# x with pads and the output laid out dense in DRAM, by chunks and pairs of chunks

### What does this kernel compute?

```python
f = sigmoid(x @ W_f.T + b_f); i = sigmoid(x @ W_i.T + b_i)
s = f + i + 1e-8
f_norm, i_norm = f / s, i / s
info = i_norm * (x @ W_h.T + b_h)
log_cum = cumsum(log(f_norm + 1e-8), axis=time)
scaling = exp(log_cum[last] - padded(log_cum)[:-1])     # product of f_norm from this step to the end
hidden = cumsum(scaling * info, axis=time) + exp(log_cum) * cond
return x + hidden
```

### What was edited?

The four chunks of group 0 get a DRAM tensor of their own, `x_first`, in which a chunk's 128 rows of 516 floats follow one another. `x_rows` and `out` are laid out by group and by pair of chunks: the 128 rows of 1032 floats of a pair follow one another, where before a partition's row held all four chunks. A transfer of a pair is then one stretch of DRAM; the store of a single unit writes every other row of 516 floats of its pair. The host lays out the inputs and puts the output back in order. The transfers keep their engines, sizes and order.

```diff
-def build(nc, x, x_rows, w_gates, w_cand, bias_in, cond_in, out, out_last):
+def build(nc, x_first, x, x_rows, w_gates, w_cand, bias_in, cond_in, out, out_last):
...
-                sp.dma_start(out[g, :, 2 * q : 2 * q + 2, :], state[:, k % 2, :, :]).then_inc(base_stored[k], 16)
+                sp.dma_start(out[g, q], state[:, k % 2, :, :]).then_inc(base_stored[k], 16)
...
-                sp.dma_start(x_tile[:, c, :], x_rows[0, :, c, :]).then_inc(first_x_loaded[c], 16)
+                sp.dma_start(x_tile[:, c, :], x_first[c]).then_inc(first_x_loaded[c], 16)
...
-                    second_x(i), flat(x_rows[1, :, 2 * i : 2 * i + 2, :])
+                    second_x(i), x_rows[1, i]
...
-                    sp.dma_start(out[g, :, h, :], info_of(u // 2)[:, u % 2, :]).then_inc(whole_stored[n], 16)
+                    sp.dma_start(out[g, h // 2, :, h % 2, :], info_of(u // 2)[:, u % 2, :]).then_inc(whole_stored[n], 16)
...
-                    state[:, k % 2, :, :], x_rows[g, :, 2 * q : 2 * q + 2, :], accum_op=ALU.add
+                    flat(state[:, k % 2, :, :]), x_rows[g, q], accum_op=ALU.add
...
-                    out[g, :, 2 * q : 2 * q + 2, :], info_of(k), accum_op=ALU.add
+                    out[g, q], info_of(k), accum_op=ALU.add
...
-                    out[g, :, h, :], info_of(k)[:, j, :], accum_op=ALU.add
+                    out[g, h // 2, :, h % 2, :], info_of(k)[:, j, :], accum_op=ALU.add
...
+        dram("x_first", (KC, P, ROW)),
         dram("x", (LATE_W, P, KC * TOK)),
-        dram("x_rows", (GROUPS, P, KC, ROW)),
+        dram("x_rows", (GROUPS, GROUP_PAIRS, P, 2 * ROW)),
...
-        dram("out", (GROUPS, P, HC, ROW), "ExternalOutput"),
+        dram("out", (GROUPS, GROUP_PAIRS, P, 2, ROW), "ExternalOutput"),
...
     rows = np.pad(xs, [(0, 0)] * 5 + [(1, 0)]).reshape(CORES, GROUPS, P, KC, ROW)
+
+    first = np.ascontiguousarray(rows[:, 0].transpose(0, 2, 1, 3))
+    rows = rows.reshape(CORES, GROUPS, P, GROUP_PAIRS, 2 * ROW).transpose(0, 1, 3, 2, 4)
+    rows = np.ascontiguousarray(rows)
```

More of the change, by code:

```diff
@@ L835 @@
         {
-            "x_dram": late[k], "x_rows_dram": rows[k], "w_gates_dram": gates, "w_cand_dram": cand,
+            "x_first_dram": first[k], "x_dram": late[k], "x_rows_dram": rows[k], "w_gates_dram": gates, "w_cand_dram": cand,
             "bias_dram": bias, "cond_dram": conds[k],
@@ L843 @@
     lasts = np.stack([r.results[k]["out_last_dram"] for k in range(CORES)])
-    outs = outs.reshape(CORES, GROUPS, P, HC, GB, PAD)[..., 1:].copy()
+    outs = outs.transpose(0, 1, 3, 2, 4, 5).reshape(CORES, GROUPS, P, HC, GB, PAD)[..., 1:].copy()
     outs[:, -1, :, -1] = lasts.reshape(CORES, 2, P, 2, TIME).transpose(0, 2, 1, 3, 4).reshape(CORES, P, GB, TIME)
```

### What did one profiled run look like?

How to read it: one execution, slowest core, us unless ns; L and a number is a source line. 1 busy time by engine, 2 the same in 40 slices (tenths; PEclk the granted TensorE clock), 3 DMA queues, 4 the chain that set the end, 5 groups by cost and what they waited for, 6 DMA issues and landing times.

```text
span 142.5 us, 1920 instructions; the slowest of 8 cores (141.2 to 142.5 us)
## 1 busy us (share of the span) xinstructions
PE 135.6 (95%) x586; PEld 109.1 (77%) x586; DVE 118.0 (83%) x106; ACT 85.3 (60%) x96; POOL 25.4 (18%) x40
## 2 busy tenths in 40 slices
PE   6998999999999999999999999999999999999960
PEld 2385888888888888888888888888888888888840
DVE  0517956699799699799899879879999999999894
ACT  3218669999999999987969859858711320000000
POOL 7100041006015025022040030020022202242000
PEclk9999999999999999999999999999999999999999
DMA  3999917995999998999518237317008989999923
GB/s 66 232 204 342 318 35 241 262 338 92 164 204 234 165 230 184 184 213 234 151 66 141 100 70 139 148 9 141 7 0 132 166 82 86 160 137 160 188 90 140
DMA packets 7066, 22.29 MB, mean 156 GB/s; under 512 B 1040, under 2 KB 1552, under 8 KB 6288
## 3 DMA queue, kind: packets, MB, share of 16 engines
q0 software_dynamic: 3024, 13.69, 53.7%
q1 hardware_dynamic: 4032, 8.48, 18.3%
HBM read 14.77 MB, written 7.40 MB: 156 GB/s over the span
## 4 chain that ended last, share of the span: by engine, by line
PE 86%; DMA 6%; DVE 2%; issue 2%; SPq 1%; ACT 1%; DVEq 1%; ACTq 0%
PE logits L772 27%; PE logits L770 27%; PE logits L771 27%; PE logits L731 6%; DMA x_tile<-x_rows_dram 6%; DVE retain L589 1%; DVE retain L635 1%; DVEq L59 0%; ACT wg_high L381 0%; ACT x_high L358 0%; DVE x_tile L635 0%; SPq L231 0%; SPq L241 0%; SPq L242 0%; SPq L239 0%
## 5 line engine op out<-in xcount | busy, mean ns | idle before, releaser
L770 PE MATMUL logits<-x_high,wg_high 128*128 128x512 f32 x108 | 42.0, 389 | 0.0
L771 PE MATMUL logits<-x_low,wg_high 128*128 128x512 f32 x108 | 42.0, 389 | 0.0
L772 PE MATMUL logits<-x_high,wg_low 128*128 128x512 f32 x108 | 42.0, 389 | 0.0
L770 PE MATMUL logits<-x_high,wc_high 128*128 128x512 f32 x64 | 24.9, 389 | 0.0
L771 PE MATMUL logits<-x_low,wc_high 128*128 128x512 f32 x64 | 24.9, 389 | 0.0
L772 PE MATMUL logits<-x_high,wc_low 128*128 128x512 f32 x64 | 24.9, 389 | 0.0
L772 PEld LDWEIGHTS logits<-x_high,wg_low 128*128 128x128 f32 x108 | 20.3, 188 | 4.2
L771 PEld LDWEIGHTS logits<-x_low,wg_high 128*128 128x128 f32 x108 | 20.3, 188 | 4.2
L770 PEld LDWEIGHTS logits<-x_high,wg_high 128*128 128x128 f32 x108 | 20.3, 188 | 4.1
L543 DVE TENSOR_TENSOR_SCAN state<-retain,start_at 128x1032 f32<-128x1032 f32 x8 | 18.5, 2307 | 2.9 <-ACT retain L406 2.9
L553 DVE TENSOR_TENSOR_SCAN total<-retain,ones_at 128x516 f32<-128x516 f32 x16 | 19.4, 1215 | 0.0
(11 more groups left out here) (59 smaller groups left out, 161.8 us busy)
## 6 DMA issues: line engine op xcount, KB each, us to landing
state<-x_rows_dram POOLq DMA_DIRECT2D x8, 516.0 KB, 6.6
out_dram<-state SPq DMA_DIRECT2D x6, 516.0 KB, 5.0
x_high<-x_dram POOLq DMA_DIRECT2D x2, 1024.0 KB, 9.1
x_low<-x_dram POOLq DMA_DIRECT2D x2, 1024.0 KB, 10.8
weight<-w_gates_dram SPq DMA_DIRECT2D x7, 256.0 KB, 7.2
out_dram<-state POOLq DMA_DIRECT2D x3, 516.0 KB, 7.0
x_tile<-x_rows_dram SPq DMA_DIRECT2D x4, 258.0 KB, 8.1
state<-x_rows_dram SPq DMA_DIRECT2D x2, 516.0 KB, 7.5
```

The costliest lines, as they stand in the source:

```text
L770: nc.tensor.matmul(bank[:, :], high, xh, start=c == 0, stop=False)
L771: nc.tensor.matmul(bank[:, :], high, xl, start=False, stop=False)
L772: done = nc.tensor.matmul(bank[:, :], low, xh, start=False, stop=c == KC - 1)
```

### How long did it take before?

| | before |
|---|---|
| median of 3 runs | 146.07 us (146.03 to 147.21) |
| the profiled execution | 144.12 us, span of its slowest core 142.5 us |
| spans of the 8 cores | 141.2 to 142.5 us |
| TensorE busy | 135.6 us (95%), granted clock 1.000 on this core |
| VectorE, ScalarE, GpSimd busy | 118.0, 85.3, 25.4 us |
| DMA | 7066 packets, 22.29 MB |
| GpSimd's queue (q0), SyncE's queue (q1) | 53.7% and 18.3% of the DMA engines' span |
| chain that ended last | PE 86%, DMA 6%, DVE 2%, issue 2% |

### Faster or slower?

New time over old: 0.9905, so faster.

| | before | after |
|---|---|---|
| median of 19 runs each | 145.40 us (144.27 to 147.21) | 143.96 us (143.34 to 145.37) |
| ratio | | 0.9905, 95% interval 0.9882 to 0.9928 |
| the profiled execution | 144.12 us | 144.39 us |
| span of its slowest core | 142.5 us | 142.2 us |
| spans of its 8 cores | 141.2 to 142.5 us | 141.2 to 142.2 us |

The kernel became 0.95% faster. The three runs of before that were known when the prediction was made (146.07 us) lay high; over 19 runs the median is 145.40 us. The two profiled executions differ by less than the medians do, and the other way: the one of before is among its fastest. So the answer had to come from many executions, of which the spans of all cores are known, and from single cores of the traces.

The account below looks back on a forecast made before the run. The prediction took TensorE's chain, 86% of the span, as the bound; of at most 1.0 us (0.7 at the second chunk, perhaps 0.3 at the first) it expected about a quarter: 146.07 - 0.3 = 145.8 us, range 144.7 to 147.0.

Parts of the forecast that it names:

- its wait at the second chunk: TensorE's first stage: 0.7 us wait for the second chunk of x, which TensorE could take if it landed sooner.
- The place: Transfers ahead of TensorE: the only place a DRAM layout can act, in the trace the second chunk of x.
- transfers of the second half: Base loads, stores and sums into DRAM: claimed to end nobody's wait on the chain.
- two rows: Early loads: dense 256 KB weight chunks land in 7.2 us, gapped 258 KB x chunks in 8.1 us.
- bandwidth shared with the weights: First loads: bandwidth shared with weight loads, rather than gaps, seems to set the pace; about a quarter of the gain expected.
- the 1.0 us that it allowed: Start of TensorE's work: at most 1.0 us, from 0.7 us at the second chunk and perhaps 0.3 us at the first.
- the other side that the prediction named: First chunks: packed rows come a tenth slower, TensorE starts 0.8 to 1.6 us later, about 147.5 us; slower by over 1%: 0.15.
- about 0.3 was forecast: Whole kernel: expected gain of 0.3 us, 146.07 to 145.8 us, about a quarter of the at most 1.0 us.
- a late first chunk: TensorE's wait behind the first chunk of x: 0.3 us, of which perhaps 0.3 us gained if it comes sooner.
- within 1%: Whole kernel: time changes by no more than 1% either way, chance 0.70.
- the stated range: Whole kernel: forecast time between 144.7 and 147.0 us.

### Why was the prediction wrong in its size and right in its place?

**The main cause.** The first four chunks of x, laid out dense, land sooner, and TensorE's first stage of 60 matmuls, the only place where it waits for data, ends sooner on the slowest of the eight cores: its wait at the second chunk falls away, and fewer cores keep long matmuls, at the lower level of TensorE's clock, up to about 10 us. With the first chunks made dense alone the kernel took 143.93 us, 0.9938 of before (0.9911 to 0.9965), the same time as with the whole change (143.96 us; 0.9905, 0.9882 to 0.9928; the intervals overlap). With the pairs and the output made dense and the first chunks left gapped, in a tensor of their own, it was 0.9980 (0.9951 to 1.0010). Over all traced cores in which the chunk was issued in its usual place:

| | gapped first chunks, 48 cores | dense, 32 cores |
|---|---|---|
| first chunks, issue to landing, mean | 7.4 us | 6.4 us |
| first chunk there after 4.8 us | 12 cores | 0 |
| split of the second chunk starts, mean | 9.70 us | 8.97 us |
| split of the second chunk starts after 10 us | 15 cores | 1 |
| TensorE idle by over 0.05 us within its first stage | 17 cores | 1 |
| weight chunks, issue to landing, mean | 7.8 us | 8.0 us |
| pairs of group 1, issue to landing, mean | 8.1 us | 9.7 us |

**The place was right.** The prediction held that a layout can act only ahead of TensorE, at the first two chunks, and that transfers of the second half end no wait on the chain. Through the second stage TensorE takes 114.01 us on the slowest cores of both kernels, and the dense pairs alone changed nothing that can be measured.

**The step that failed: how much of the landing time is the gaps.** The prediction read two rows, 7.2 us for dense weight chunks and 8.1 us for gapped x chunks, held that bandwidth shared with the weights sets the pace rather than gaps, and took a quarter of the 1.0 us that it allowed. The two rows are those of one core, and the weights were no measure of what dense rows give: in the mean over the eight cores of the same trace the gapped chunks landed in 7.3 us and the weights in 7.6. Made dense, the x chunks fell further below the weights: 5.4 us against 7.6 on the slowest core after, 6.4 against 8.0 in the mean over 32 cores. So the other side that the prediction named, dense rows landing a tenth slower, did not come either. On the slowest traced cores the second stage began 0.80 us sooner, about the 0.7 us that TensorE had waited at the second chunk. Executions of the kernel before in which no core's span was above 143.25 us took 144.58 us in the median (29 of them), those of the kernel after 143.92 us (18): 0.66 us where about 0.3 was forecast.

**The step that was missing: an idle stretch before the first matmuls can keep TensorE's clock low.** The prediction priced a late first chunk at its lateness, at most 0.3 us. The spans of the kernel before have a second group 1.7 us above the rest: 53 of 584 cores had spans above 143.25 us, most of them near 143.7 (30 more lie between 142.75 and 143.25), where the kernel after has 1 of 152. With eight cores that is 28 of 57 executions, and those took 145.35 us against 144.58, 0.77 us more. A core of this group was traced with gapped chunks: the first chunk came at 5.45 us, TensorE stood idle for 0.82 us among its warm-ups (matmuls without use that keep it at work until the data is there), and up to about 10.6 us its matmuls of 512 columns started 0.43 us apart, after that 0.23. 512 columns in 0.43 us is the lower level of the clock, 1.2 GHz; 0.23 us belongs to the upper, 2.4 GHz. The granted clock in the rows reads 1.00 in this stretch, as on a quick core; the level shows in the spacing of the matmuls alone. Two more cores of this group were traced, one with gapped chunks (143.5 us) and one with dense (143.8 us); on both the first chunk was there by 4.8 us, and TensorE waited for the cast of the first weights, 0.52 and 0.53 us, before its matmuls stayed long to about 10 us. So what these cores share is the idle stretch, whether x or the weights came late; not every such stretch does it, as another core with dense chunks waited 0.74 us for the first weights and was quick at once. With nine warm-ups in place of six, and the gapped layout, no core of 92 was above 143.25 us and the time fell by 0.42% (ratio 0.9958, 0.9929 to 0.9986). With the first chunk some 4 us late in the dense layout the time was 2.4% above the kernel before; besides the lateness itself, it took 14.7 to 16.0 us on the eight traced cores from the first matmul of the first stage to the first of the second, against 13.7 us where the 60 matmuls ran short and without a wait. So TensorE's idle time was moved by itself, both ways. The page "TensorE: Matmul & The Clock Gate" of the Trainium skill says, under "Part 1: The HAM clock gate (the "warmup" mystery)", that the array's default is 1.2 GHz, that activity releases it to 2.4 GHz, and that one kernel counts different numbers of slow matmuls from run to run. The traces agree: between two cores of one execution the spacing fell at 10.6 us on one, while on the other the matmuls from 6.9 us on already started 0.23 us apart.

**The sum.** On averages over the executions counted here, of several chips: before 144.97 us (57), after 143.98 (19). Half of those of before lose 0.77 us to the upper group, 0.38 us in the mean; the rest of these 0.99 us would be the earlier chunks, with about the 0.66 us of the others. By this estimate a third is the clock and two thirds the earlier arrival. The runs with nine warm-ups do not bear it out: with gapped chunks they took 0.42% off, about 0.6 us, and with dense chunks 0.59% (0.9941, 0.9920 to 0.9963), so the layout added some 0.25 us and not 0.66, with intervals that overlap. The division therefore stays open; the traces show both, the waits within the first stage gone and fewer late rises of the clock, but not their shares. The medians of the result lie further apart, 1.44 us; no spans are on record for its 19 executions of before, so the remainder can't be placed. The forecast of 145.8 us started from three runs that lay 0.7 us above the median of 19; by the ratio "within 1%" was borne out, the stated range was not.

**What stays open.** Why a gapped chunk lands later was not tried apart from the gap itself: the number of packets is the same, and rows at other gaps or alignments were not run. Gapped first chunks in a tensor of their own had 10 of 234 cores in the upper group, fewer than the 53 of 584 of before, so the tensor apart may help a little; its ratios, 0.9974 and 0.9980, can't be told from 1. A small part for the dense pairs can't be excluded either. Why cores 6 and 7 end later is not known: in the traces with dense first chunks the stretch from the first matmul of the second stage to the end took 122.25 to 122.78 us on these two, and 121.89 to 122.27 us on all other traced cores counted here.

### What carries over to other kernels?

When eight cores must all end, price a transfer ahead of the first matmul by its late cases, not by the one traced core: a delay of under 1 us on a tenth of the cores showed in half of all executions. Lay what the first matmuls wait for dense in DRAM, and hold TensorE at work until the data is there; on the cores where a gap kept the matmuls long it cost more than twice its length. Where spans of many executions are at hand, look at their distribution before reading the chain of one.

### What did the runs show of the hardware that was not expected?

- Loads of 128 rows of 2064 bytes took 6.4 us in the mean when the rows followed one another and 7.4 us with three rows' length between them, at the same number of packets. The loads behind them were issued earlier (the pairs of group 1 at 8.8 us against 10.5 in the mean) and took longer (9.7 us against 8.1), so the first 20 us moved the same bytes in another order of arrival.
- An idle time in front of the first stage does not always cost clock. With the first chunks dense alone one core waited 0.53 us and its matmuls stayed long to 10.5 us, while a core of the kernel before waited 1.34 us and ran quick at once. TensorE's rows of these two:

```profile
1.91 3.91 PE L726 MATMUL logits<-ripple 128*128 128x512 bf16 x8
6.34 1.19 PE L731 MATMUL logits<-x_high,wg_high 128*128 128x512 f32 x2 [0.53 <-ACT wg_high L362]
7.33 1.06 PE L731 MATMUL logits<-x_low,wg_high 128*128 128x512 f32 x2
```

```profile
1.91 2.92 PE L726 MATMUL logits<-ripple 128*128 128x512 bf16 x8
6.17 0.70 PE L731 MATMUL logits<-x_high,wg_high 128*128 128x512 f32 x2 [1.34 <-ACT wg_high L362]
6.70 0.63 PE L731 MATMUL logits<-x_low,wg_high 128*128 128x512 f32 x2
```

The warm-ups before differ: eight in 2.92 us, so their length had already fallen, against eight in 3.91 us, all of them long. But that does not decide it alone. Another core of the first of these executions ran its eight warm-ups in 3.62 us, all long as well, waited 0.74 us, and was quick at once:

```profile
1.91 3.62 PE L726 MATMUL logits<-ripple 128*128 128x512 bf16 x8
6.27 0.70 PE L731 MATMUL logits<-x_high,wg_high 128*128 128x512 f32 x2 [0.74 <-ACT wg_high L362]
6.80 0.63 PE L731 MATMUL logits<-x_low,wg_high 128*128 128x512 f32 x2
```

On the three traced cores whose matmuls stayed long to about 10 us, no warm-up had been short when the gap came. What decides between such a core and the quick one above, no run here shows.
